# 29 steps in place of 32 in a chunked gated recurrence on eight cores, with the first x products reordered

## The edit

It begins every column 3 steps later in its warm part (21 and 5 warm steps in place of 24 and 8) and moves the boundaries of columns by 4 steps in time, so that the passes through Wp come at steps 0, 4, 8 and so on. Step 0 then has a zero state: it has no gate R, no products with the state and no kept part, and its gates Z and C of own columns come straight from x_sums. Three-part products of gates and candidates start at step 14, those of the pass at 12. Weights arrive in another order; the units run in the order Z, C, R, with the last four inside steps 1 to 3. Five peak reductions go from the first part to steps 1 to 4 and on, and the low part of Wp is made wholly in the first part. The ring of staged blocks has 6 slots for 5. ACT converts the past inputs in place of GpSimd, one part ahead of the loop and three after steps 3, 8 and 14. Rows of the float16 states and past inputs are padded to 96 elements, so h_hi and its kin are no longer contiguous.

```diff
 R, Z, C, PR = range(4)
 GATES = (R, Z, C)
-OWN_LEN, OWN_WARM, OWN_LEAD = 8, 24, 1
-OWN = OWN_LEAD + SHARE // OWN_LEN
-PAST_LEN, PAST_WARM = 24, 8
+OWN_LEN, OWN_WARM, SHIFT = 8, 21, PROP
+CHUNKS = SHARE // OWN_LEN
+OWN = CHUNKS + 1
+PAST_LEN, PAST_WARM = 24, 5
 PASTS = PAST // PAST_LEN
 COLS = OWN + PASTS
 STEPS = OWN_WARM + OWN_LEN
-assert STEPS == PAST_WARM + PAST_LEN and PAST % PAST_LEN == 0 and OWN_WARM % OWN_LEN == 0
-FULL_FROM = 15
-assert FULL_FROM % PROP
-QUADS = STEPS // PROP
+assert STEPS == PAST_WARM + PAST_LEN and PAST % PAST_LEN == 0
+assert OWN_WARM % PROP == 1 and PAST_WARM % PROP == 1 and STEPS % PROP == 1
+FULL_FROM, PASS_FULL_FROM = 14, 12
+assert FULL_FROM % PROP == 2 and PASS_FULL_FROM % PROP == 0 and PASS_FULL_FROM < FULL_FROM
+QUADS = STEPS // PROP + 1
 LAST = STEPS - 1
 REUSED = STEPS - PAST_LEN - 1
 WIDE = PASTS + 1
-OWN_BLOCKS = OWN + OWN_WARM // OWN_LEN
+OWN_AHEAD = -OWN_WARM % OWN_LEN
+OWN_BLOCKS = OWN + (OWN_WARM + OWN_AHEAD) // OWN_LEN
 PAST_BLOCKS = PASTS + 1
 OWN_PARTS, PAST_PARTS = 2, 4
+ROW = 96
+assert OWN <= ROW and PAST_BLOCKS <= ROW
...
 W_BLOCKS = 7
 H_BLOCK = 3
 P_BLOCK = 6
-SLOTS = 5
+SLOTS = 6
 BLOCK = KT * DIM
-ARRIVALS = [("w", 0), ("w", 1), ("w", 2), ("past", 0), ("w", 3), ("w", 4), ("w", 5), ("w", 6),
+W_ORDER = [Z, C, R, P_BLOCK, H_BLOCK + R, H_BLOCK + Z, H_BLOCK + C]
+ARRIVALS = [("w", Z), ("w", C), ("w", R), ("w", P_BLOCK), ("past", 0), ("w", H_BLOCK + R), ("w", H_BLOCK + Z), ("w", H_BLOCK + C),
             ("past", 1), ("past", 2), ("past", 3)]
+SUMS_SLOT = ARRIVALS.index(("w", H_BLOCK + R))
+assert SUMS_SLOT + SLOTS >= len(ARRIVALS) and SUMS_SLOT < SLOTS
 W_PIECES, PAST_PIECES, OWN_PIECES = 2 * W_BLOCKS, PAST_PARTS, OWN_PARTS
-EARLY_PEAKS = 5
 PEAKS = W_PIECES + OWN_PIECES + PAST_PIECES + 1
-PEAK_STEPS = list(range(FULL_FROM, LAST - 1))
-PAST_PEAKS = [n for n in PEAK_STEPS if n % PROP != PROP - 1][:PAST_PIECES]
-assert len(PEAK_STEPS) == PEAKS - 1 - EARLY_PEAKS
+PEAK_STEPS = [1, 2, 3, 4, PASS_FULL_FROM] + list(range(PASS_FULL_FROM + 1, LAST))
+PAST_PEAKS = [17, 18, 19, 21]
+assert len(PEAK_STEPS) == PEAKS - 1 and len(PAST_PEAKS) == PAST_PIECES
+PAST_SPLIT_AT = {3: 1, 8: 2, 14: 3}
 SEAMS = COLS
...
+        past_sums = ring[:, SUMS_SLOT, 0:2 * REUSED * KT * PASTS].rearrange("p (g n m c) -> p g n m c", g=2, n=REUSED, m=KT)
         x_own = sb("x_own", [P, OWN_LEN, KT, OWN_BLOCKS])
         x_hi = sb("x_hi", [P, OWN_LEN, KT, OWN_BLOCKS], F16)
         x_lo = sb("x_lo", [P, OWN_LEN, KT, OWN_BLOCKS], F16)
-        past_hi = sb("past_hi", [P, PAST_LEN, KT, PAST_BLOCKS], F16)
+        past_hi = sb("past_hi", [P, PAST_LEN, KT, ROW], F16)[:, :, :, 0:PAST_BLOCKS]
         x_sums = sb("x_sums", [P, len(GATES), OWN_LEN, KT, OWN_BLOCKS])
         vecs = sb("vecs", [P, 5, KT])
...
-        h_hi, h_lo, rh_hi, rh_lo = [sb(n, [P, KT, OWN], F16) for n in ("h_hi", "h_lo", "rh_hi", "rh_lo")]
+        h_hi, h_lo, rh_hi, rh_lo = [sb(n, [P, KT, ROW], F16)[:, :, 0:OWN] for n in ("h_hi", "h_lo", "rh_hi", "rh_lo")]
         rh, carry, kept, taken = [sb(n, [P, KT, OWN]) for n in ("rh", "carry", "kept", "taken")]
...
         def states_before(n):
-            return 1 + n + n // PROP
+            return n + (n + PROP - 1) // PROP
+        def full_states_before(n):
+            return states_before(n) - 1
+        def step_lows(n):
+            return n + 1 >= FULL_FROM or n % PROP == 0 and n >= PASS_FULL_FROM
+        def lows_after(n):
+            return sum(step_lows(i) + (after_prop(i) and i >= FULL_FROM) for i in range(1, n + 1))
         def lows_before(n):
...
-        CANDIDATE_UNITS = UNITS.index((C, 0, 0))
+        UNITS = [(g, part, m) for g, part in ((Z, 0), (Z, 1), (C, 0), (R, 1), (C, 1), (R, 0)) for m in range(KT)]
+        STARTING = UNITS.index((R, 0, 0))
+        UNITS_AT = {1: [STARTING, STARTING + 1], 2: [STARTING + 2], 3: [STARTING + 3]}
+        OPENED_AT = 3
+        def kept_to(g, part):
+            return (UNITS.index((g, part, KT - 1)) + 1) // 2
...
         @block.gpsimd
         def _(pool):
-            for n in range(PAST_PARTS):
-                i = arrival("past", n)
-                pool.wait_ge(loaded[i], 16)
-                nc.gpsimd.tensor_scalar(past_hi[:, n * PAST_FOLD:(n + 1) * PAST_FOLD], staged(i), X_SCALE, None, ALU.mult).then_inc(past_hi_ready, 1)
             def past_keep(n):
...
+            def first_gate(g, dst, func):
+                for j in range(2):
+                    act.wait_ge(x_kept[j], kept_to(g, 0))
+                phase, first = own_at(0)
+                nc.scalar.activation(dst[:], x_sums[:, g, phase, :, first:first + OWN], func, scale=1.0 / SUM_SCALE).then_inc(own_done[g], 1)
+            def split_past(n):
+                i = arrival("past", n)
+                act.wait_ge(loaded[i], 16)
+                nc.scalar.activation(past_hi[:, n * PAST_FOLD:(n + 1) * PAST_FOLD], staged(i), ACT.Copy, scale=X_SCALE).then_inc(past_hi_ready, 1)
...
             split_x(1)
             for m in range(1, KT):
                 split_first(m)
+            act.wait_ge(bias_ready, 1)
+            def seed_first(g):
+                for j in range(2):
+                    act.wait_ge(x_kept[j], kept_to(g, 1))
+                seed(1, g)
+            keep(0)
             split_x(2)
-            act.wait_ge(bias_ready, 1)
-            def seed_first(g):
-                for j in range(2):
-                    act.wait_ge(x_kept[j], (UNITS.index((g, 0, KT - 1)) + 1) // 2)
-                act.wait_ge(banks_opened, 1)
-                seed(0, g)
-            after = {2: 1, 4: 2, 8: 3, 10: 4, 12: 5, 14: 6}
-            for u in range(0, LATE_UNITS, 2):
-                keep(u)
-                if u in after:
-                    split_w(after[u])
-                if u == CANDIDATE_UNITS - 4:
-                    seed_first(R)
-                    seed_first(Z)
-                if u == CANDIDATE_UNITS:
-                    gate(R, r_gate, ACT.Sigmoid, 0)
-                    gate(Z, z_gate, ACT.Sigmoid, 0)
-                    seed_next(0, R)
-                    seed_next(0, Z)
-                    past_gate(R, past_r, ACT.Sigmoid, 0)
-                    past_gate(Z, past_z, ACT.Sigmoid, 0)
-                if u == CANDIDATE_UNITS + 2:
-                    seed_first(C)
-            gate(C, cand, ACT.Tanh, 0)
-            seed_next(0, C)
-            keep(LATE_UNITS)
+            act.wait_ge(banks_opened, 1)
+            seed_pass(0, 0)
+            seed_pass(0, 1)
+            keep(2)
+            split_w(C)
+            keep(4)
+            keep(6)
+            split_w(R)
+            first_gate(Z, z_gate, ACT.Sigmoid)
+            keep(8)
+            split_w(P_BLOCK)
+            split_past(0)
+            keep(10)
+            first_gate(C, cand, ACT.Tanh)
+            seed_first(Z)
+            keep(12)
+            split_w(H_BLOCK + R)
+            past_gate(Z, past_z, ACT.Sigmoid, 0)
+            past_gate(C, past_cand, ACT.Tanh, 0)
+            keep(14)
+            split_w(H_BLOCK + Z)
+            own_passed(0)
+            past_passed(0)
+            keep(16)
+            seed_first(R)
+            split_w(H_BLOCK + C)
+            keep(18)
+            seed_first(C)
             for n in range(1, STEPS):
                 if after_prop(n):
-                    own_passed(n // PROP - 1)
-                    past_gate(C, past_cand, ACT.Tanh, n - 1)
+                    if n > 1:
+                        own_passed(n // PROP)
+                        past_gate(C, past_cand, ACT.Tanh, n - 1)
                     gate(R, r_gate, ACT.Sigmoid, n)
                     keep_past(n, R)
                     seed_next(n, R)
                     gate(Z, z_gate, ACT.Sigmoid, n)
-                    past_passed(n // PROP - 1)
+                    if n > 1:
+                        past_passed(n // PROP)
                     keep_past(n, Z)
+                    if n == 1:
+                        keep(STARTING)
                     gate(C, cand, ACT.Tanh, n)
                     seed_next(n, Z)
                 else:
                     gate(R, r_gate, ACT.Sigmoid, n)
+                    if n == PROP:
+                        for j in range(2):
+                            act.wait_ge(x_kept[j], kept_to(R, 0))
                     seed_next(n, R)
                     past_gate(C, past_cand, ACT.Tanh, n - 1)
                     gate(Z, z_gate, ACT.Sigmoid, n)
                     keep_past(n, R)
                     seed_next(n, Z)
+                    if n == 2:
+                        keep(STARTING + 2)
                     gate(C, cand, ACT.Tanh, n)
                     keep_past(n, Z)
                 seed_next(n, C)
                 past_gate(R, past_r, ACT.Sigmoid, n)
                 past_gate(Z, past_z, ACT.Sigmoid, n)
-                if after_prop(n):
-                    for j, done in enumerate((own_done, past_done)):
-                        act.wait_ge(done[PR], n // PROP)
-                        seed_pass(j)
-                if n == 1:
```

(147 more changed lines are left out.)

152 lines of the change are left out of this document (78 added, 74 removed).

## What the kernel has to compute

```python
do_prop = ((t + 1) % 4 == 0) & (t < T - 1)
def step(h, inp):
    x_t, prop = inp
    z = sigmoid(concat([x_t, h]) @ Wz + bz)
    r = sigmoid(concat([x_t, h]) @ Wr + br)
    h_cand = tanh(concat([x_t, r * h]) @ Wh + bh)
    h_new = (1.0 - z) * h + z * h_cand
    h_next = where(prop, tanh(h_new @ Wp + bp), h_new)
    return (h_next, h_new)
_, ys = lax.scan(step, h0, (xs, do_prop))
out = x + transpose(ys, (1, 0, 2))
```

## The kernel as it stood

| what | before |
|---|---|
| median of three runs, us | 272.25 |
| the profiled execution's own time, us | 273.96 |
| its span on the slowest core, us | 272.2 |
| spans of the eight cores, us | 266.6 to 272.2 |
| PE busy, us (share), matmuls | 246.7 (91%), 6736 |
| DVE busy, us | 211.0 (78%) |
| ACT busy, us | 165.2 (61%) |
| GpSimd (POOL) busy, us | 53.5 (20%) |
| steps; x units ahead of step 1 | 32; 24 |

### Its profile

The page is one execution under the profiler, slowest core; times in us unless marked ns, Lnnn a source line. Parts: engine busy times, 40 slices in busy tenths (PEclk is TensorE's granted clock), DMA queues, the critical chain, the costliest instruction groups (busy, mean ns, idle before and its releaser), DMA issues.

```text
span 272.2 us, 15014 instructions; the slowest of 8 cores (266.6 to 272.2 us)
## 1 busy us (share of the span) xinstructions
PE 246.7 (91%) x6736; PEld 232.8 (86%) x6736; DVE 211.0 (78%) x469; ACT 165.2 (61%) x426; POOL 53.5 (20%) x54
## 2 busy tenths in 40 slices
PE   2679799779999999999999999999999999899993
PEld 1348588569999998889999999999999999899993
DVE  1628995988988888878785889768778888868885
ACT  3445673139788777677664756566564766567641
POOL 0003509901322322223200000000001222212210
PEclk9979999999999999999999999999999999999998
DMA  6999795000000000000000000000000000100010
GB/s 130 236 314 340 216 314 185 2 0 6 5 2 5 4 5 4 5 2 5 5 4 5 5 5 2 5 6 4 5 5 5 4 5 5 61 25 5 4 63 19
DMA packets 5537, 13.76 MB, mean 51 GB/s; under 512 B 480, under 2 KB 3808, under 8 KB 4704
## 3 DMA queue, kind: packets, MB, share of 16 engines
q1 hardware_dynamic: 5184, 12.70, 15.0%
q10 hardware_dynamic: 288, 0.08, 0.3%
HBM read 11.73 MB, written 1.05 MB: 47 GB/s over the span
## 4 chain that ended last, share of the span: by engine, by line
PE 78%; DVE 11%; issue 4%; DMA 3%; SPq 2%; ACT 1%; DVEq 0%
PE own_bank L862 38%; PE past_bank L862 31%; DVE w_store L540 4%; PE spare L862 4%; DMA x_own<-x_own_in 3%; PE spare L967 2%; PE spare L973 2%; PE spare L970 2%; SPq L308 1%; DVE peaks L606 1%; DVE x_sums L551 1%; DVE h_hi L644 1%; DVE rh_hi L622 1%; DVE past_bank L688 1%; DVE taken L638 1%
## 5 line engine op out<-in xcount | busy, mean ns | idle before, releaser
L862 PE MATMUL own_bank<-h_hi,w_store 128*128 128x65 f16 x1568 | 59.2, 193 | 3.4 <-DVE h_hi L661 0.9
L862 PEld LDWEIGHTS own_bank<-h_hi,w_store 128*128 128x128 f16 x1568 | 53.3, 97 | 5.3 <-issue 4.9
L862 PE MATMUL past_bank<-past_hi,w_store 128*128 128x64 f16 (+1 forms) x1312 | 53.8, 193 | 0.6 <-issue 0.6
L862 PEld LDWEIGHTS past_bank<-past_hi,w_store 128*128 128x128 f16 x1312 | 46.3, 98 | 0.9 <-issue 0.8
L432 ACT ACTIVATE own_bank<-x_sums 128x260 f32<-128x260 f32 x96 | 36.9, 392 | 5.9 <-DVE x_sums L551 3.9
L862 PE MATMUL past_bank<-past_h,w_store 128*128 128x64 f16 x1024 | 39.7, 194 | 0.4 <-issue 0.4
L862 PEld LDWEIGHTS past_bank<-past_h,w_store 128*128 128x128 f16 x1024 | 34.2, 98 | 0.6 <-issue 0.5
L862 PE MATMUL own_bank<-rh_hi,w_store 128*128 128x65 f16 x784 | 29.9, 193 | 0.7 <-DVE rh_hi L622 0.4
L862 PEld LDWEIGHTS own_bank<-rh_hi,w_store 128*128 128x128 f16 x784 | 26.8, 97 | 1.7 <-issue 1.2
L638 DVE SCALAR_TENSOR_TENSOR taken<-cand,z_gate 128x260 f32<-128x260 f32 x32 | 13.9, 434 | 17.2 <-ACT cand L389 16.8
L345 POOL TENSOR_SCALAR past_hi<-ring 128x1560 f16<-128x1560 f32 x4 | 19.7, 4929 | 34.2 <-DMA ring<-x_past_in 34.2
(11 more groups left out here) (103 smaller groups left out, 426.7 us busy)
## 6 DMA issues: line engine op xcount, KB each, us to landing
ring<-w_in SPq DMA_DIRECT2D x6, 1024.0 KB, 11.7
ring<-x_past_in SPq DMA_DIRECT2D x4, 780.0 KB, 7.3
ring<-w_in SPq DMA_DIRECT2D x4, 256.0 KB, 6.3
x_own<-x_own_in SPq DMA_DIRECT2D x2, 272.0 KB, 6.9
x_own<-x_own_in SPq DMA_DIRECT2D x1, 544.0 KB, 8.5
out<-y SPq DMA_DIRECT2D x1, 512.0 KB, 2.7
out<-y SPq DMA_DIRECT2D x1, 384.0 KB, 3.6
out<-y SPq DMA_DIRECT2D x1, 128.0 KB, 1.9
```

What stands on the lines that cost most here:

```text
L862: return nc.tensor.matmul(dst, weights, v, start=False, stop=True, skip_group_check=True)
```

## A guess before measuring

The prediction took TensorE to bound the kernel from 59 to 263 us and VectorE ahead of that. Its sum was 272.25 - 11.7 (loop, net) + 1.5 (light steps) - 13 (first part), 249 us, range 244 to 256.

## Measured

The kernel now needs 11.0% less time.

The changed kernel takes 242.03 us (four executions, 241.67 to 243.00) against 272.0 us for the kernel before: the ratio is 0.8905, 95% interval 0.8874 to 0.8936, 30 us less. The prediction was 249 us, range 244 to 256. In a later set of runs the same kernel took 242.09 us against 272.64 us, ratio 0.8848 [0.8787, 0.8909].

The account below looks back on a forecast made before the run.

Parts of the forecast that it names:

- The loop's products: In the loop, steps, recurrent products, fills and a pass dropped: 560 products fewer at 31 ns, 17.5 us less.
- The padding: Padded rows of float16 states and past inputs: expected to bring nothing, as own and past products already run at one pace.
- The x units moved into steps 1 to 3: Four x units of 12 products each, moved from the first part into the loop, cost 5.8 us there.
- The first part: Ahead of the loop, VectorE as neck loses peak reductions (6 us) and GpSimd stalls (2.5 us twice): 13 us less.
- What the light steps give back: In light steps, peak reductions and conversions on ScalarE, with both engines nearly full, give back about 1.5 us.
- The strongest way to the other side: Columns' ends miss the tolerance, so the sequential loop runs after 249 us for well over 1,000 us; chance of slower 0.03.

## Looking back

### Why the prediction was wrong

The kernel fell from 272.0 to 242.0 us, 30 us, where 23 us and 249 us had been forecast; the time lies 2 us below the range of 244 to 256 us. The direction and both places of the gain, a shorter loop and an earlier start of it, were right. The main cause of the outcome is three steps less and a short first step, some 560 products fewer in the loop, worth about 15 of the 30 us; the stalls of VectorE beside GpSimd come next with 6 us. The loop, from step 1's new state to the last step's, went from 198.7 to 181.2 us (17.5 us), and step 1's state came at 48.6 in place of 61.0 us (12.4 us). Taken one at a time: the kernel before with only the past inputs converted by ScalarE took 266.3 in place of 272.6 us (6.3 us); the changed kernel with five peak reductions put back ahead of the loop had cores at 241.2 in place of 238.9 us (2.3 us); with the four x units put back ahead of the loop 241.4 us (2.5 us); with unpadded rows 242.1 us (3.2 us). That leaves about 15 of the 29 us between median cores for three steps less and the short first step, by subtraction; the changed kernel with eight light steps more was 5.3 us a step longer, 16 us for three, though two of the three dropped were full ones.

- **The loop's products** (right). 560 products fewer at 31 ns had been put at 17.5 us. Between the kernel before and the changed kernel with unpadded rows the loop fell by 13.5 us (198.7 to 185.2), though it had got two x units (1.2 us by the run that took them out of steps 2 and 3) and two conversions ahead of steps 4 and 9. Step 4 takes 6.6 us beside 4.6 us for a plain light step, and step 9 takes 7.2 us beside 6.8 us for the like step before: 2.4 us. The sum is 17.1 us. The run with eight light steps more bears the rule out only in part: 42.5 us for products worth 36.5 us, since around each pass TensorE waits for a chain through ScalarE and VectorE.
- **The padding** (the step that failed most). Padding the rows of the float16 states and past inputs had been put at nothing, "since own and past products already run at one pace". They do not. The rows behind it were 96 own products in 3.00 us, 31.3 ns each, and one group of 16 past products of 0.49 us, 30.6 ns. The trace of the kernel before has, in one step:

```profile
155.49 0.67 PE L862 MATMUL past_bank<-past_hi,w_store 128*128 128x64 f16 x16
156.00 0.64 PE L862 MATMUL past_bank<-past_h,w_store 128*128 128x64 f16 x16
156.47 0.67 PE L862 MATMUL past_bank<-past_hi,w_store 128*128 128x64 f16 x16
```

From start to start, 16 products of past_hi, whose rows were 130 bytes, take 0.51 us or 31.9 ns each, and 16 of past_h, as many columns from rows of 128 bytes, 0.47 us or 29.4 ns. The difference was there to be read. Padding alone made the kernel before 2.7 us faster by its median core, and taking it away made the changed kernel 3.2 us slower.
- **The x units moved into steps 1 to 3** (wrong in size). The four groups of 12 x products had been put at 5.8 us in the loop and as much saved ahead of it, so at nothing. With all of them ahead of step 1 the kernel is 2.5 us slower: in steps 2 and 3 a unit of 1.4 us lengthens the step by 0.6 us, as TensorE was idle there while gates and states were made.
- **The first part** (right in mechanism). VectorE had been named as its neck, slowed by operations beside GpSimd's conversions and by peak reductions. The stalls were put at 5 us, from two places, and measured 6.3 us when in the kernel before the conversions alone went to ScalarE. A core's stalled operations add up to 6.6 us there, as operations behind those two were held as well, rh_hi for 1.91 in place of 0.42 us. The five reductions were put at 6 us of VectorE and measured 2.3 us by the median core, as VectorE has slack until 30 us after the change. The last split ended at 43.5 us where 46 us had been forecast, and step 1's state came 12.4 us earlier with two of the moved x units still ahead of it. With the conversions back on GpSimd the changed kernel took 8 us more (247.0 in place of 238.9 us, median of eight cores at 0.97 or more). TensorE's clock has a part in it, as it fell to 0.50 behind the stalls: the three cores with the highest mean clock took 241.4 to 243.6 us, the other five 245.3 to 251.1 us. The Trainium skill, SBUF — State Buffer, section Who interferes with whom, says that a VectorE instruction with two inputs in SBUF contends with a GpSimd instruction that reads SBUF, and that tensor_reduce does not on this chip. The traces agree: two-input operations took up to 3.2 and 4.3 us in place of 0.2 and 1.2 us beside GpSimd's conversions, while a reduction of 1.20 us at 41.95 us of the trace before, when GpSimd was busy, kept its length.
- **What the light steps give back** (too small). 1.5 us had been put down to peaks and conversions. The peaks cost 0.4 us. The conversions on ScalarE cost 2 to 3 us: up to 2.0 us in step 4, which with the conversions on GpSimd took 5.4 us in place of 6.6 us even at a granted clock of 0.81, and 1.0 us in step 9, 7.2 us where in the kernel with eight light steps more a light step behind a pass without a conversion took 6.2 us.
- **The strongest way to the other side**, that ends of columns no longer meet and the sequential loop runs, did not come about: the median is 242 us and the chain ends with the tests' products.

The missing 7 us are thus the padding (about 3 us), the units that fill idle time (2.5 us), and about 1.5 us that no run here tells apart, in which the stalls, larger than forecast, and the conversions on ScalarE, dearer than forecast, pull opposite ways.

### What to carry to other kernels

Where short matmuls set the pace, compare their pace across operands in the trace, by the distance between starts of groups: 31 to 32 ns for rows of 130 bytes beside 29.4 ns for rows of 128 bytes was the sign here, and padding the rows gained about 3 us over some 4,300 products. Rows of 144 bytes served as well as 192. Work that must be done at some time (x products, peak reductions) costs least inside steps whose engine waits for others, but look at each engine by itself: reductions hid on VectorE but for 0.4 us, x products by more than half on TensorE, and the two conversions on ScalarE in light steps stood in the chain in full. A GpSimd conversion of 4.2 us can hold a VectorE operation beside it for most of that time, even one on four elements (3.20 in place of 0.22 us), and the TensorE that waits behind it can lose its clock as well: with the conversions back on GpSimd it was idle for 8.7 us on one core, and its granted clock was 0.50 from 51 to 58 us.

### What the runs showed of the hardware

A float16 moving operand of 65 columns took 31.0 to 32.0 ns a product where its rows were 130 bytes apart and 30.3 to 30.5 ns with 144 or 192 bytes, by the medians of the operands in full steps at full clock. One of 64 columns took 31.3 or 31.4 ns with rows of 130 bytes, 29.6 ns with 144 or 192 and 29.3 to 29.6 ns with 128. The Trainium skill, TensorE: Matmul & The Clock Gate, section Back-to-back issue gap, gives N / 2.4 + about 2.5 ns for the isolated gap between matmuls at the full clock, and says that this is too little at small N where each matmul has its own weight load; as an estimate the formula makes 29.2 ns for 64 columns and 29.6 ns for 65. Each product here has its weight load, and the traces lie only 0.1 to 0.4 ns above the formula for 64 columns from rows of 128 bytes, 0.7 to 0.9 ns above it for padded rows of 65 and 1.4 to 2.4 ns for unpadded ones, so the weight load added little here. Which step between 2 and 16 bytes a row start needs was not tried.

The conversion of 1,560 float32 elements a partition to float16 took 1.52 us on ScalarE and 4.1 us or more on GpSimd (mean 4.9 us on the slowest core of the kernel before).

Beside such a conversion on GpSimd VectorE was held in operations with two inputs (3.20 us for 4 elements in place of 0.22) and in one with a single input (4.25 us in place of 0.29), and not in a reduction of 1.20 us.

With idle time of TensorE behind these stalls came a granted clock of 0.50 ahead of step 1: on all eight profiled cores with the conversions back on GpSimd, on two of eight in the kernel before (after 50 us), and on none of 16 in the changed kernel.
